# First rows of an attention kernel moved alone, an unread product beside each first max tile, six banks and a closing chain in halves

## The chip, the cores and the metric

One core of a Trainium2 chip runs the kernel; seven other cores are idle. The metric is the device time of one execution in microseconds (us). Before the change it is 460.35 us, the median of three runs (457.63 to 461.05).

The core has five engines with queues of their own: TensorE (PE; its weight loads are listed as PEld), VectorE (DVE), ScalarE (ACT), GpSimd (POOL) and SyncE (SP). SP and ACT issue the DMA transfers here. Engines wait for each other through semaphores, and each engine takes its instructions in order.

## The reference, cut to what matters

For 8 images of 512 tokens and 128 channels, attention with 16 heads of 8 channels and a relative position bias, plus a gated feed-forward part, both on the layer-normalised input:

```python
xn = layernorm(x)
a  = layernorm(xn) * ln_g + ln_b
q, k, v = split_heads(a @ w_qkv + b_qkv)                  # 16 heads, 8 channels each
scores = q @ k.T * 8 ** -0.5 + bias(i - j)                # bias = sinusoids(i - j) @ w_rel
attn = softmax(scores) @ v
r  = sigmoid(mix(xn, mu_r) @ W_r.T)                       # mix: with the token before
kv = relu(mix(xn, mu_k) @ W_k.T) ** 2 @ W_v.T
out = x + (attn @ w_out + b_out) + r * kv
```

## The kernel before, in words

**Tiles.** Heads form four groups of four. A tile is 128 x 512: 128 queries of one head against all keys (a max tile, whose row maxima give the shift of the softmax) or 128 keys against all queries (a score tile, on which the exponential is taken). Each image has 64 max tiles and 64 score tiles, in 16 steps of four and four. Query and key operands `Q` and `K` hold rows of 24 products of split (high and low) numbers and 24 rows for the bias; even heads lie in partitions 0 to 49, odd heads in partitions 64 to 113. So a max tile uses 48 rows of one half of the array (L558, `max_tile_of`), a score tile 50 rows (L572, `score_tile_of`).

**Who does what.** PE makes a max tile into one of three banks `max_ps`, DVE reduces it (L806, `reduce_tile`) and frees the bank; six steps later (`LEAD = 6`) PE makes the score tile into one of three banks `sc_ps`, ACT takes its exponential into `probs` (L646), and PE multiplies four of them with `V` into `av_ps` (L584, `av`, once in a step). When a group's 16 max tiles are reduced, DVE splits the maxima into two parts (L818, L820), PE transposes them (`m0` to `m3`, L532), ACT copies them out (L713), and SP loads them into rows 48 and 49 of `Q` (`load_m`). One more bank, `sh_ps`, is shared by the small products: transposes of the normalised input (`xaT`, `xnT`), `q`, `k`, `v`, `r`, `kf`, `kv`, the heads' output (`o0` to `o3`) and the output product (`out`). `PLAN` says after which tile of which step each of them stands; `take_bank` makes each wait until the one before has been read.

**Through HBM.** The rows of `Q` and `K` stand in another layout than PE makes them, so `q` and `k` are written to `scratch` (L294, `write_part`) and loaded back group by group (L286, `load_rows`, `load_slab`); `rel_scratch` does the same for the bias once.

**Start.** Before the first step there are 24 max tiles (four times `LEAD`) of image 0. Ahead of them DVE computes the statistics of all images, `q` and `k` of image 0 are made, written and loaded, and PE runs transposes that nobody reads (`keep_warm`, L590). Between the 24 tiles PE makes `v`, `r`, `kf`, `m0` and `kv` of image 0 (`between`). All parts of all heads are written in two transfers for each of `rel`, `q` and `k`; only then is group 0 loaded.

**Order.** The body is written three times: the first image, a hardware loop over images 1 to 6, and the last. Each body runs 16 steps; in it the next image's small products are made, its rows written and loaded, and its first 24 max tiles computed. In the last body the last six steps have no max tiles. After it: one more `av`, ACT copies `av_ps` to `o_raw` (L657), PE transposes it (L484), DVE divides by the sums (L842, L845), PE transposes (L484), ACT copies to `oT` (L706), PE makes the output product (L489), DVE adds the residual (L829), SP stores.

## Time and profile before

| | us |
|---|---|
| median of three runs | 460.35 (457.63 to 461.05) |
| the profiled execution | 460.65 |
| its span, first to last instruction | 458.4 |
| PE busy | 425.4 (93% of the span) |
| DVE busy | 357.8 (78%) |
| ACT busy | 329.7 (72%) |
| POOL busy | 182.5 (40%) |
| mean granted clock of PE | 0.95 of full |

The profiled execution lies 0.30 us over the median. Busy shares are means over the span; a PE that is listed as busy at half its clock does half the work, so the line of the granted clock is read beside them. "Idle before, releaser" behind a group says how long the engine had been idle and which instruction's end let it go on. In the chain of waits each piece is the work that what follows it waited for.

### The profile page before, as it was taken

The page shows a single profiled execution, that of the slowest core. Times are in us where ns is not written, and L with a number is a line of the kernel's source. Part 1 is how long each engine was busy: PE and PEld are TensorE (multiplying, and loading weights), DVE is VectorE, ACT ScalarE, POOL GpSimd, SP SyncE. Part 2 cuts the span into 40 slices and gives each one's busy share as a digit, 9 for nine tenths or more (in the row PEclk, how much of TensorE's full clock was granted, in tenths as well). Part 3 has the DMA queues.
Part 4 walks back from the last instruction along what each step waited for, and adds up shares of the span by engine and source line. Part 5 has one row for each costly group of instructions (what it writes and reads, how often), then busy time and mean ns, then how long its engine had stood idle before and what let it go on. Part 6 is the DMA issues. An engine that isn't in the chain of part 4 may idle for free.

```text
span 458.4 us, 9575 instructions
## 1 busy us (share of the span) xinstructions
PE 425.4 (93%) x2566; PEld 184.1 (40%) x2566; DVE 357.8 (78%) x688; ACT 329.7 (72%) x644; POOL 182.5 (40%) x303
## 2 busy tenths in 40 slices
PE   5578999999999999999999999999999999988984
PEld 3444433344434434443434333443444443423322
DVE  6846688888888798889888888879888888889511
ACT  2110587778878888788778888888878877877771
POOL 3536235425715453444615571545344461231000
PEclk9955599999999999999999999999999999999995
DMA  8970024113422153212611342215321261111000
GB/s 228 310 196 4 0 83 163 47 44 114 143 93 83 61 181 122 82 59 76 206 59 61 109 146 96 81 61 182 121 82 59 76 205 58 62 52 51 3 23 23
DMA packets 32508, 44.75 MB, mean 98 GB/s; under 512 B 5409, under 2 KB 12961, under 8 KB 32491
## 3 DMA queue, kind: packets, MB, share of 16 engines
q1 hardware_dynamic: 31667, 43.43, 29.5%
q10 hardware_dynamic: 824, 1.12, 0.7%
q8 instruction: 8, 0.13, 0.1%
q14 instruction: 9, 0.07, 0.1%
HBM read 20.12 MB, written 23.04 MB: 94 GB/s over the span
## 4 chain that ended last, share of the span: by engine, by line
PE 83%; DVE 9%; DMA 3%; issue 2%; ACT 2%; SPq 0%; ACTq 0%; DVEq 0%
PE max_ps L558 31%; PE av_ps L584 28%; PE sh_ps L489 9%; PE sc_ps L572 6%; DVE maxima L806 6%; PE sh_ps L496 5%; PE sh_ps L484 3%; PE sh_ps L532 2%; DMA scratch<-parts_k 1%; ACT probs L646 1%; DMA K<-scratch 1%; DVE stats L761 1%; DMA x_all<-x 1%; DMA o_scratch<-o_raw 1%; DVE xn_tok L795 1%
## 5 line engine op out<-in xcount | busy, mean ns | idle before, releaser
L806 DVE TENSOR_REDUCE maxima<-max_ps 128x1 f32<-128x512 f32 x512 | 322.0, 684 | 67.2 <-PE max_ps L558 66.2
L646 ACT ACTIVATE probs<-sc_ps 128x512 f32<-128x512 f32 x512 | 276.4, 604 | 63.1 <-PE sc_ps L572 60.9
L558 PE MATMUL max_ps<-K,Q 48*128 48x512 f32 x512 | 196.4, 466 | 13.5 <-DVE maxima L806 7.8
L572 PE MATMUL sc_ps<-Q,K 50*128 50x512 f32 x512 | 191.4, 454 | 1.0 <-ACT probs L646 0.9
L558 PEld LDWEIGHTS max_ps<-K,Q 48*128 48x128 f32 x512 | 85.9, 191 | 143.1 <-DVE maxima L806 122.2
L584 PE MATMUL av_ps<-probs,V 128*32 128x512 f32 x1024 | 138.1, 611 | 0.7 <-ACT probs L646 0.7
L572 PEld LDWEIGHTS sc_ps<-Q,K 50*128 50x128 f32 x512 | 84.0, 186 | 11.4 <-ACT probs L646 7.8
L939 POOL TENSOR_TENSOR V<-v_stage,row_sb 128x32 f32<-128x32 f32 x128 | 27.9, 253 | 68.8 <-PE av_ps L584 51.2
L584 PEld LDWEIGHTS av_ps<-probs,V 128*32 128x32 f32 x1024 | 20.4, 108 | 34.2 <-ACT probs L646 25.8
L893 POOL TENSOR_SCALAR res<-res_next 128x512 f32<-128x512 f32 x8 | 5.0, 621 | 51.9 <-issue 51.9
L657 ACT COPY o_raw<-av_ps 128x512 f32<-128x512 f32 x32 | 18.8, 588 | 9.3 <-PE av_ps L584 5.7
L978 POOL TENSOR_TENSOR kact<-relu 128x512 f32<-128x512 f32 x8 | 8.3, 1041 | 40.5 <-ACT relu L692 40.5
L496 PE MATMUL sh_ps<-xaT,w_sb 128*128 128x256 f32 (+1 forms) x58 | 21.5, 454 | 0.5 <-ACT xaT L670 0.5
L713 ACT CAST nm_rows<-sh_ps 32x128 fp32r<-32x128 f32 x32 | 8.2, 255 | 12.0 <-PE sh_ps L532 11.7
L954 POOL TENSOR_SCALAR mix_a<-xnT,c_sb 128x512 f32<-128x512 f32 x16 | 11.1, 696 | 13.5 <-ACT xnT L665 11.9
L893 POOL TENSOR_SCALAR parts_k<-full_k 128x512 fp32r<-128x512 f32 x7 | 4.3, 621 | 29.4 <-ACT full_k L678 29.4
L532 PEld LDWEIGHTS sh_ps<-idf,maxima 128*32 128x32 f32 x32 | 3.1, 96 | 28.4 <-issue 11.2
L999 POOL TENSOR_TENSOR oT<-oC,invC 128x512 f32<-128x512 f32 x7 | 8.9, 1278 | 13.2 <-DMA invC<-inv_scratch 13.2
L532 PE MATMUL sh_ps<-idf,maxima 128*32 128x128 f32 x32 | 9.2, 286 | 5.3 <-DVE maxima L820 4.2
L697 ACT COPY v_stage<-sh_ps 128x512 f32<-128x512 f32 x8 | 4.8, 601 | 12.2 <-PE sh_ps L489 12.2
L496 PEld LDWEIGHTS sh_ps<-xaT,w_sb 128*128 128x128 f32 x58 | 9.0, 196 | 11.0 <-issue 11.0
L829 DVE TENSOR_TENSOR y_sb<-sh_ps,res 128x512 f32<-128x512 f32 x8 | 5.5, 684 | 9.6 <-PE sh_ps L489 9.6
(81 smaller groups left out, 336.6 us busy)
## 6 DMA issues: line engine op xcount, KB each, us to landing
o_scratch<-o_raw SPq DMA_DIRECT2D x28, 256.0 KB, 2.1
Q<-scratch SPq DMA_DIRECT2D x64, 96.0 KB
K<-scratch SPq DMA_DIRECT2D x62, 96.0 KB
scratch<-parts_q SPq DMA_DIRECT2D x8, 512.0 KB, 2.7
scratch<-parts_k SPq DMA_DIRECT2D x7, 512.0 KB, 2.7
scratch<-parts_q SPq DMA_DIRECT2D x8, 256.0 KB, 2.9
out<-y_sb SPq DMA_DIRECT2D x8, 256.0 KB, 2.4
scratch<-parts_k SPq DMA_DIRECT2D x7, 256.0 KB, 3.0
```

What stands on the lines that cost most here:

```text
L484: last = nc.tensor.transpose(sh_ps[:, j * P:(j + 1) * P], src[:, j * P:(j + 1) * P], idf[:, :])
L489: last = nc.tensor.matmul(sh_ps[:, j * P:(j + 1) * P], lhs[:, j * P:(j + 1) * P], w_sb[:, w, :], start=True, stop=True)
L496: last = nc.tensor.matmul(sh_ps[:, tokens], w_sb[:, w, :], rhs[:, tokens], start=True, stop=True)
L532: nc.tensor.transpose(sh_m, maxima[:, g % 2, 1].rearrange("p h a c -> p (h a c)").bitcast(fp32), idf[:, :]).then_inc(m_made, 1)
L558: nc.tensor.matmul(max_ps[:, bank(tile), :], Q[part, head // 2, i * P:(i + 1) * P], K[part, head // 2, :], start=True, stop=True).then_inc ...
L572: nc.tensor.matmul(sc_ps[:, bank(4 * s + i), :], K[part, head // 2, kt * P:(kt + 1) * P], Q[part, head // 2, :], start=True, stop=True).th ...
L584: last = nc.tensor.matmul(av_ps[VW * hg:VW * (hg + 1), :], V[:, kt, 4 * g + hg, :], probs[:, (4 * s + i) % RING, :], start=kt == 0, stop=k ...
L646: nc.scalar.activation(probs[:, (4 * s + i) % RING, :], sc_ps[:, bank(4 * s + i), :], ACT.Exp, scale=SCALE).then_inc(probs_ready, 1)
L657: nc.scalar.copy(o_raw[:, :], av_ps[:, :]).then_inc(o_raw_ready, 1)
L806: nc.vector.tensor_reduce(maxima[:, g % 2, 0, hg % 2, 0, col:col + 1].bitcast(fp32), max_ps[:, bank(tile), :], AX.X, ALU.max, negate=True) ...
L939: last = nc.gpsimd.tensor_tensor(V[:, j, 4 * g:4 * g + 4, 0:HD], v_stage[:, j, cols_of].rearrange("p (h d) -> p h d", d=HD), row_sb[:, 0, ...
L954: nc.gpsimd.tensor_scalar(mix_a[:, :], xnT[:, 1:], c_sb[:, mu:mu + 1], 0.0, ALU.mult, ALU.add)
```

## The change

1. **First rows alone.** `write_heads` writes the rows of chosen heads, in one transfer for each half of the partitions. The rows of the first four heads (group 0, `FIRST`) of `rel`, `q` and `k` are written and loaded first; the other heads' rows (`OTHERS`) are written when group 0 has landed, and groups 1 to 3 are loaded after that. The late images of `x` (4 to 7) are loaded at the end of SP's opening instead of at its start, and the later weights near the start.
2. **Statistics.** DVE takes the first parts of `q` and `k` before the statistics of images 1 to 3; those of images 4 to 7 move into steps 3, 4, 7, 8 and 11 of the first body (`late_statistics`), and the rest of their normalisation factors to the end of POOL's first body (`newton_later`).
3. **Unread products.** Behind each of the 24 first max tiles PE makes the same product of the head in the other half of the partitions, into a bank that nobody reads then. 52 unread transposes stand where 40 were; `r`, `kf` and `kv` stand earlier between the tiles, and POOL's order follows.
4. **End.** The last 24 score tiles go round six banks, three of `sc_ps` and three of `max_ps`. The closing chain runs in two halves of 256 tokens, in banks of its own.

```diff
@@ first rows, on SP (ACT does the same for k)
+        def write_heads(eng, tensor, src, of, part, heads, signal):
+            slots = [a for a, which in enumerate(of) if which == part]
...
+            for p in range(2):
+                channels = slice(HALF * p + HD * heads.start, HALF * p + HD * heads.stop)
+                eng.dma_start(by_channel[channels, slots[0]:slots[-1] + 1:step, :],
...
+        FIRST, OTHERS = slice(0, 2), slice(2, H2)
-            write_part(sp, scratch[0], parts[0], Q_PARTS, 1, scratch_written[0])
+            write_heads(sp, scratch[0], parts[0], Q_PARTS, 1, FIRST, first_written[0])
...
+            load_rows(sp, Q, 0, scratch[0], FIRST, slab_loaded[0])
+            sp.wait_ge(slab_loaded[0], 64)
+            for part in range(2):
+                write_heads(sp, rel_scratch, rel_parts, Q_PARTS, part, OTHERS, other_rel_written)
+            for part in range(2):
+                write_heads(sp, scratch[0], parts[0], Q_PARTS, part, OTHERS, others_written[0])
...
@@ unread products, on PE
+            def unread(tile, parity):
+                g, i = tile // 16, tile % 16 // 4
+                pair = 2 * g + MAX_HEADS[tile % 4] // 2
+                part = slice(HALF * parity, HALF * parity + KMAX)
+                nc.tensor.matmul((av_ps[:, :], sc_ps[:, 2, :])[parity], Q[part, pair, i * P:(i + 1) * P], K[part, pair, :], start=True, stop=True)
-            keep_warm(40)
+            keep_warm(52)
-            between = {2: "v", 6: "r", 10: "kf", 16: "m0", 20: "kv"}
+            between = {2: "v", 5: "r", 8: "kf", 13: "kv", 16: "m0"}
             for t in range(4 * LEAD):
                 max_tile_of(t, 0)
+                beside(t)
@@ statistics, on DVE
+LATE_STEPS = (3, 4, 7, 8, 11)
+            def late_statistics(step):
+                if step in LATE_STEPS:
+                    n = LATE_STEPS.index(step)
...
+                    if n < B - EARLY:
+                        raw_statistics([EARLY + n])
+                    else:
+                        statistics(range(EARLY, B))
+                        dve.sem_inc(later_stats, 1)
@@ the last 24 score tiles and the end
+DRAIN = 4 * (STEPS - LEAD)
+DRAIN_BANKS = (1, 3, 2, 5, 0, 4)
+                n = drain_bank(tile)
+                return sc_ps[:, n, :] if n < 3 else max_ps[:, n - 3, :]
...
+                elif tile >= DRAIN + len(DRAIN_BANKS):
+                    pe.wait_ge(probs_ready, n - len(DRAIN_BANKS) + 1)
...
-            for name in ("o3", "onT", "out"):
-                use(name, B - 1)
+            halves = [slice(2 * h, 2 * h + 2) for h in range(2)]
+            for h, blocks in enumerate(halves):
+                pe.wait_ge(tail_raw_ready, h + 1)
+                for n, j in enumerate(range(TB)[blocks]):
+                    last = nc.tensor.transpose(max_ps[:, h, n * P:(n + 1) * P], o_raw[:, j * P:(j + 1) * P], idf[:, :])
+                last.then_inc(tail_made, 1)
...
```

How the order of instructions moves, at three places. A row names the line, the operation, its output and inputs, the shape, and what it waits for; a row that only repeats the one above it is left out.

PE from the last unread transposes to the second small product; before:

```order
L590 MATMUL av_ps<-idf 128x128 x40
L558 MATMUL max_ps<-K,Q 128x512 [waits slab0_loaded,krel0_loaded,weights_loaded,qrel0_loaded,rel_full_ready,parts_k_ready]
L558 MATMUL max_ps<-K,Q 128x512 x2
L489 MATMUL sh_ps<-w_sb,xaT 128x128 [waits xnT_ready]
L489 MATMUL sh_ps<-w_sb,xaT 128x128 x3
L558 MATMUL max_ps<-K,Q 128x512 [waits rows_maxed] x4
L489 MATMUL sh_ps<-w_sb,xrT 128x128 [waits xr_ready,v_staged]
```

and in the change (L607 is the max tile, L652 the unread product):

```order
L660 MATMUL av_ps<-idf 128x128 x52
L607 MATMUL max_ps<-K,Q 128x512 [waits slab0_loaded,krel0_loaded,weights_loaded,qrel0_loaded,rel_full_ready,parts_k_ready]
L652 MATMUL av_ps<-K,Q 128x512
L607 MATMUL max_ps<-K,Q 128x512
L652 MATMUL sc_ps<-K,Q 128x512
L541 MATMUL sh_ps<-w_sb,xaT 128x128 [waits xnT_ready]
L541 MATMUL sh_ps<-w_sb,xaT 128x128 x3
L607 MATMUL max_ps<-K,Q 128x512 [waits rows_maxed]
L652 MATMUL sc_ps<-K,Q 128x512
L541 MATMUL sh_ps<-w_sb,xrT 128x128 [waits xr_ready,v_staged]
```

An unread product stands behind each max tile and waits for nothing of its own, and `r` comes one tile earlier.

SP from the low part of `q` to the loads of group 1 (shapes: partitions x slots x tokens); before:

```order
L294 DMA scratch<-parts_q 128x512 [waits parts_q_ready]
L398 DMA w_sb<-weights 128x640
L286 DMA Q<-rel_scratch 24x2x512 [waits rel_written]
L286 DMA Q<-scratch 24x2x512 [waits scratch_q_written]
L286 DMA Q<-scratch 24x2x512 [waits scratch_k_written]
L286 DMA K<-scratch 24x2x512 x2
L384 DMA K<-kr_sb 26x6x512 x2
L286 DMA Q<-rel_scratch 24x6x512 x2
```

and in the change:

```order
L330 DMA scratch<-parts_q 16x512 [waits parts_q_ready]
L313 DMA Q<-rel_scratch 24x2x512 [waits first_rel_written]
L313 DMA Q<-scratch 24x2x512 [waits first_q_written]
L330 DMA rel_scratch<-rel_parts 48x2x512 [waits slab0_loaded]
L330 DMA rel_scratch<-rel_parts 48x512 x2
L330 DMA scratch<-parts_q 48x2x512 x2
L330 DMA scratch<-parts_q 48x512 x2
L424 DMA K<-kr_sb 26x2x512 x2
L313 DMA Q<-rel_scratch 24x2x512 [waits other_rel_written]
L313 DMA Q<-scratch 24x2x512 [waits others_k_written,others_q_written]
L313 DMA K<-scratch 24x2x512 x2
L424 DMA K<-kr_sb 26x4x512 x2
```

Before group 0 is loaded, a quarter of the rows is written instead of all; the loads of group 1 now stand behind eight more writes on SP.

DVE in the first body, from the maxima of group 1; before:

```order
L820 TENSOR_REDUCE maxima<-maxima 128x2x8 [waits m_high]
L806 TENSOR_REDUCE maxima<-max_ps 128x1 [waits max_tile] x16
L818 TENSOR_REDUCE maxima<-maxima 128x2x8 [waits m_made,rows_maxed]
L820 TENSOR_REDUCE maxima<-maxima 128x2x8 [waits m_high]
L806 TENSOR_REDUCE maxima<-max_ps 128x1 [waits max_tile] x16
```

and in the change:

```order
L913 TENSOR_REDUCE maxima<-maxima 128x2x8 [waits m_high]
L899 TENSOR_REDUCE maxima<-max_ps 128x1 [waits max_tile] x5
L854 BN_STATS stats<-x_all 128x6 [waits x_late_loaded]
L854 BN_STATS stats<-x_all 128x6 x3
L899 TENSOR_REDUCE maxima<-max_ps 128x1 [waits max_tile] x4
L854 BN_STATS stats<-x_all 128x6 x4
L899 TENSOR_REDUCE maxima<-max_ps 128x1 [waits max_tile] x7
```

Statistics that stood ahead of all reduces stand between those of steps 3 and 4, and in the same way in steps 7, 8 and 11.

## Rows read from the trace of the kernel before

**Rows 1.** The page: granted PE clock (tenths of full) in 40 slices of 11.46 us.

```profile
PEclk9955599999999999999999999999999999999995
```

**Rows 2.** Stretches (us): busy time of each engine (instructions), PE clock, DMA share, GB/s.

```profile
15.00:20.00 5.00, 4.19 (x39) 3.95 (x37) 4.93 (x44) 0.59 (x1) 3.72 (x5) 1.00 0.94 342
...
20.00:25.00 5.00, 0.21 (x2) 0.24 (x3) 1.65 (x3) 0.00 (x0) 3.97 (x11) 0.81 0.75 201
...
25.00:30.00 5.00, 4.64 (x15) 2.82 (x15) 3.14 (x6) 0.59 (x1) 1.84 (x8) 0.50 0.79 181
...
57.00:58.00 1.00, 1.00 (x4) 0.26 (x3) 0.93 (x3) 0.74 (x2) 0.00 (x0) 0.88 0.00 0
...
446.00:446.50 0.50, 0.10 (x4) 0.10 (x8) 0.00 (x0) 0.35 (x1) 0.00 (x0) 0.87 0.00 0
```

**Rows 3.** The chain of waits, first 25 us: start, duration (us), what.

```profile
11.14 2.33 DVE stats L761 x12
...
14.80 5.32 DMA scratch<-parts_k
...
20.80 3.64 DMA K<-scratch
```

**Rows 4.** Timeline of PE: start, duration, line, operation, count, [idle before, releaser].

```profile
6.43 2.39 PE L590 MATMUL av_ps<-idf 128*128 128x128 f32 x10
...
14.66 4.53 PE L590 MATMUL av_ps<-idf 128*128 128x128 f32 x40
...
24.79 1.19 PE L558 MATMUL max_ps<-K,Q 48*128 48x512 f32 x3 [5.60 <-DMA K<-scratch]
...
25.91 2.07 PE L489 MATMUL sh_ps<-w_sb,xaT 128*128 128x128 f32 x8
```

**Rows 5.** Timeline of DVE, the opening.

```profile
14.70 3.17 DVE L761 BATCH_NORM_STATS2 stats<-x_all 128x6 f32<-128x128 f32 x16
...
17.90 1.96 DVE L775 BATCH_NORM_AGGREGATE moments<-stats 128x2 f32<-128x6 f32 x28
...
20.43 1.25 DVE L782 TENSOR_SCALAR lny<-lnw 128x56 int32<-128x56 int32 x1
...
33.05 2.48 DVE L806 TENSOR_REDUCE maxima<-max_ps 128x1 f32<-128x512 f32 x4 [1.82 <-PE max_ps L558]
...
46.44 2.48 DVE L806 TENSOR_REDUCE maxima<-max_ps 128x1 f32<-128x512 f32 x4 [1.82 <-PE max_ps L558]
```

**Rows 6.** Timeline of PE, the first steps of the first body.

```profile
47.18 0.79 PE L558 MATMUL max_ps<-K,Q 48*128 48x512 f32 x1 [0.36 <-DVE maxima L806]
...
47.18 0.79 PE L572 MATMUL sc_ps<-Q,K 50*128 50x512 f32 x1
...
53.55 1.93 PE L584 MATMUL av_ps<-probs,V 128*32 128x512 f32 x8
...
59.01 1.07 PE L584 MATMUL av_ps<-probs,V 128*32 128x512 f32 x8
```

**Rows 7.** Timeline of DVE, one step of the first body at full clock.

```profile
63.49 2.58 DVE L806 TENSOR_REDUCE maxima<-max_ps 128x1 f32<-128x512 f32 x4 [0.37 <-PE max_ps L558]
```

**Rows 8.** The page: a DMA issue, KB each, us from issue to landing.

```profile
o_scratch<-o_raw SPq DMA_DIRECT2D x28, 256.0 KB, 2.1
```

**Rows 9.** Timeline of all engines, the last 15 us.

```profile
443.14 2.06 ACT L646 ACTIVATE probs<-sc_ps 128x512 f32<-128x512 f32 x4 [0.53 <-PE sc_ps L572]
...
446.40 1.93 PE L584 MATMUL av_ps<-probs,V 128*32 128x512 f32 x8 [0.69 <-ACT probs L646]
...
448.40 0.59 ACT L657 COPY o_raw<-av_ps 128x512 f32<-128x512 f32 x1 [2.05 <-PE av_ps L584]
...
449.13 1.09 PE L484 MATMUL sh_ps<-idf,o_raw 128*128 128x128 f32 x4 [0.80 <-ACT o_raw L657]
...
452.84 2.05 PE L489 MATMUL sh_ps<-w_sb,oT 128*128 128x128 f32 x8 [0.77 <-ACT oT L706]
...
454.93 0.69 DVE L829 TENSOR_TENSOR y_sb<-sh_ps,res 128x512 f32<-128x512 f32 x1 [4.08 <-PE sh_ps L489]
```

More of the change, by code:

```diff
@@ L76, in since_bank, with drain_bank @@
     return back
+DRAIN = 4 * (STEPS - LEAD)
+DRAIN_BANKS = (1, 3, 2, 5, 0, 4)
+def drain_bank(tile):
+    return DRAIN_BANKS[(tile - DRAIN) % len(DRAIN_BANKS)]
 def rows_of(head, count):
@@ L162, in build, with score_ps @@
         sh_m = sh_ps[0:32, 0:P]
+        def score_ps(tile, b):
+            if isinstance(b, int) and b == B - 1 and tile >= DRAIN:
+                n = drain_bank(tile)
+                return sc_ps[:, n, :] if n < 3 else max_ps[:, n - 3, :]
+            return sc_ps[:, bank(tile), :]
         def product_of(n, b):
@@ L404, in _ @@
+            sp.wait_ge(other_rel_written, 64)
+            load_rows(sp, Q, KREL, rel_scratch, second, qrel_loaded[1])
+            for n in range(2):
+                sp.wait_ge(others_written[n], 64)
             load_slab(1)
[L405 to L406 removed]
+            load_krel(last_groups, krel_loaded[2])
+            load_rows(sp, Q, KREL, rel_scratch, last_groups, qrel_loaded[2])
+            load_m(0, 0)
@@ L453, in _ @@
             bodies(sp, body)
-            store(B - 1)
-            sp.wait_ge(y_stored, 16 * B)
+            for h in range(2):
+                sp.wait_ge(tail_y_ready, h + 1)
+                blocks = slice(2 * h, 2 * h + 2)
+                sp.dma_start(out[B - 1].rearrange("(j p) c -> p j c", p=P)[:, blocks], y_sb[:, blocks]).then_inc(y_stored, 16)
+            sp.wait_ge(y_stored, 16 * (B + 1))
         @block.tensor
@@ L1060, in body @@
                     place_v(2, b + 1)
+                if kind == "first":
+                    newton_later(range(EARLY, B), 1)
             bodies(pool, body)
```

169 lines of the change are left out of this document (112 added, 57 removed).

## The prediction

> **What bounds the kernel now.** I read the line of the granted clock first, because a busy PE says little without it. It is full nearly everywhere, but half in the slices from about 23 to 57 us and in the last one [rows 1]. The steady middle, where PE is busy 93% of the span at full clock, is not touched by the change; so everything is decided in the first 62 us and the last 15. Next I read the stretches. From 15 to 20 us PE runs unread transposes at full clock; from 20 to 25 it is busy 0.21 of 5 us, and a mean clock of 0.81 there means that it fell at 20 + 0.62 x 5 = 23.1 us, before the first max tile at 24.79; the mean of 0.88 in 57 to 58 puts its return at 57.2 [rows 2, 4]. The chain of waits says what the first max tile waited for: 2.33 us of statistics on DVE ahead of the low parts, then 5.32 us of writing `k`, then 3.64 us of loading it [rows 3]. In the opening at half clock a small product takes PE 2.07 us [rows 4], more than DVE needs for three banks, so DVE makes four reduces in 2.48 us and then waits 1.82 for PE [rows 5]: 4.30 us for four tiles, where DVE alone would need 2.48. At the end ACT makes four exponentials in 2.06 us and then waits 0.53 for a score tile, and after the last of them everything stands in one line from 446.40 to 455.62 [rows 9].
>
> The profiled execution took 460.65 us; the sum is made against it, and it lies 0.30 over the median of 460.35.
>
> **First rows alone.** DVE's 2.33 us of statistics no longer stand ahead of the low parts; I count 0.4 us for the write's start, as it now comes in more pieces and ACT's copy of `k` is next to be late (ends: 0 and 2.33). The write starts near 14.4 instead of 14.80. A transfer of 256 KB lands 2.1 us after its issue where the queues are quiet [rows 8]; the pieces are 64 KB and less, and the 1 MB of late images and three quarters of the rows are out of the way. So landing near 16.5, two load issues (0.45), 2.1 again, and the 0.35 that lie between the end of the load (24.44) and the first max tile: 19.4. The 52 transposes at 4.53 / 40 = 0.113 us last 5.9 us and end near 19.7 [rows 4]. I take **20.2** for the first max tile, half a us above, since pieces share a queue; with landings as slow as before it would be 23.5 [rows 3]. Gain **4.6** (1.3 to 5.1).
>
> **Clock at the first max tile.** With that PE idles half a us instead of 5.60 [rows 4], so it starts at full clock. That transposes hold it, rows show: ten of them from 6.43 took 0.24 us each, the forty from 14.66 took 0.113, so the clock rose while PE ran nearly nothing else, and stayed 1.00 [rows 2, 4]. The Trainium skill, "TensorE: Matmul & The Clock Gate", section "Part 4: PE-mode transpose", says that a transpose "doesn't count as PE-busy the same way" and that full clock doesn't engage for it; by that the opening would begin at half clock, which is the first rival below. The trace disagrees with it here.
>
> **Opening.** At full clock a small product takes about 1.0 us, less than the 1.9 that DVE needs for three banks, so DVE is the bound: 24 reduces at 0.62 (2.48 / 4) are 14.9, plus 0.6 for the first tile and 0.4 for the split of the maxima. The unread product costs nothing as long as it runs in the other half of the array: the max tile and the score tile at 47.18 lie in different halves, start together and both take 0.79 [rows 6]. Without that cover it would cost 0.2 us each at full clock, still inside DVE's 0.62. I add 1.4 for waits that come up. The rows of groups 1 to 3 are 3 x 0.75 x 768 KB = 1.73 MB, 5 us at 342 GB/s; group 1's loads (0.78 MB) then take 4.3 us at the 181 GB/s of such loads [rows 2]: about 30.5, where DVE would be ready for tile 16 at 20.2 + 0.5 + 14 x 0.62 = 29.4. That is 1.0; `kv`, which now comes at tile 13, waits on POOL's square, 0.4 (ends for both: 0 and 3.5). So 17.3 us, against 24.79 to 48.3 before (the third of the four reduces from 46.44 is the 24th [rows 5]), 23.5. Gain **6.2** (4 to 7.6).
>
> **First steps of the body.** At half clock the way from the first score tile to the first `av` was 6.37 us and to the second 5.46 more [rows 6]; a step at full clock is 2.58 + 0.37 = 2.95 [rows 7]. That is 2.5 us lost in the second and, with 4.6 for the first at full clock, 1.8 in the first: 4.3 in all. Whether this comes back hangs on tiles 14 to 23, where PE has little between DVE's reduces: `kv` is behind it, and only pairs of products at a pitch of 0.62 are left. The nearest row is the end: there the clock fell at 446.4, in a stretch in which PE still made four score tiles and an `av` every 2.60 us and no idle time was longer than 0.69 [rows 2, 9]. I therefore take it that the clock falls once more around the first step and comes back some steps later, as at 57.2: gain **0.8** of the 4.3, the `m0` load that queues behind group 2's bias rows included (ends: -1 and 4.3). The Trainium skill, same page, section "Why this matters for your kernels", names idle gaps between bursts of matmuls as what lowers the clock. By that rule it would not fall here, and the sum would be the second rival; the fall at 446.4 without such a gap speaks against it.
>
> **Late statistics.** They leave a stretch in which DVE had nothing else to do, so nothing is gained there. In the first body, four times 3.17 / 4 = 0.79 us and once (21.68 - 17.90) x 16 / 28 = 2.2 us [rows 5] fall on a DVE that idles 0.37 in a step [rows 7]. PE makes the next max tiles only when banks come free; three banks allow DVE about one reduce (0.65) of delay. With both covers the cost is 0.4 for the two pairs of steps and 1.2 for step 11; with neither it is 5.4. Step 11 has no small product in the first body, so PE has little else to do there, and I take **2.8 lost**.
>
> **Last score tiles.** ACT's wait of 0.53 in a step goes where PE has only one `av` and four score tiles to make; in the three steps with a further small product PE has about that much work of its own. Of the six steps that is three and a half gaps of 0.53, **1.9** (ends: 0, and 6 x 0.53 = 3.2). What is late next is ACT.
>
> **Closing chain.** The last `av` ran at half clock, 1.93 against 1.07 [rows 6, 9]; with PE denser before it I take full clock: 0.9. From 448.40 to 455.62 are 7.22 us. In halves the first copy (0.59) counts whole and the other 6.63 us half, if every stage halves: 3.9; with fixed parts that don't halve and the clock at half, near 4.9. I take 4.4, **2.8** less. The last store has half the bytes, 0.3. Together **4.0** (2 to 4.8).
>
> **Sum.** -4.6 - 6.2 - 0.8 + 2.8 - 1.9 - 4.0 = -14.7: 460.65 - 14.7 = **446.0 us**.
>
> **Rivals.**
> - *The change doesn't do what it says: the clock is half through the opening all the same.* For it: a load that lands 2 us later leaves a gap as before, and the opening then ran 32 us at half clock although PE was busy 4.64 of 5 us [rows 2]. Against: with the unread products each max tile there uses both halves. The opening then keeps 4.30 us for four tiles, and the body its loss: 460.65 - 4.6 + 2.8 - 1.9 - 4.0 = 453.0. Chance 0.13.
> - *The clock doesn't fall at all before the end.* 3.5 more come back: 442.5. For it: twice as many products as before between the reduces. Against: the fall at 446.4. Chance 0.22.
> - *Rows come late.* Landings as slow as before (first max tile at 23.3, 3.1 lost) and 3.5 instead of 1.4 of waits at tile 16, with 1 for `m0`: 452.2. For it: twelve writes ahead of group 0 where six stood, and 181 GB/s in such loads. Against: the queues are far emptier from 10 to 20 us. Chance 0.09.
> - *Slower: the unread products run in line, at half clock.* Then each costs PE 1.19 / 3 = 0.4 to 0.79 us [rows 4, 6], 24 of them 9.6 to 19 less 6 x 0.36 of waits for DVE: 7.4 to 16.8. 460.65 - 4.6 + 7.4 + 2.8 - 5.9 = 460.4, up to 469.8; from 0.4 us each it outweighs all gains. Against: the pair at 47.18, which start together. Chance 0.03.
>
> **Numbers.** My forecast has 0.50; 0.03 is left for what I don't see. The range runs from the second rival with its own bounds, 440, to the first, 453: it leaves out the slower case, part of the late rows and tails. A change of 1% (4.6 us) is about what a measurement of this kernel can tell from none. Faster than 455.7 hold all cases but the last and the worst of the late rows: 0.92; within 1%: 0.05; slower: 0.03.
>
> **What would show it.** Right: a first max tile at 20 to 21 us with the clock at 1.0; reduces of the opening one behind the other at 0.62; the last of the 24 near 37.5; a clock that falls near the first step and is back some steps later; DVE's waits for PE gone in steps 3, 4, 7, 8 and 11, with PE waiting for reduces in 11; ACT without waits in the last steps; under 5 us from the last `av` to the last addition. Wrong: the clock half at the first max tile; pairs of max and unread products that start one after the other; a gap of over 2 us before tile 16; a first body (first to sixteenth `av`) that is over 3 us longer than late statistics can explain.

## The result, and the profile after

The changed kernel takes **454.33 us** (median of four runs, 453.61 to 454.78), the kernel before 459.99 beside it; the ratio is **0.9883**, 95% interval 0.9841 to 0.9924. The forecast was 446.0 with a range of 440 to 453: the sign is right, the gain is 5.7 us and not 14.7. The profiled execution took 454.65 with a span of 452.87 (before 458.42). Some executions of a kernel run in a slower state at a lower granted clock; all medians and ratios from here on are of the others.

The line of the clock on the page, which answers to [rows 1], 40 slices of 11.3 us:

```profile
PEclk9965799789999999999999999999999999999999
```

Half speed no longer begins at 23 us; it begins in the third slice, fills the fourth and ends in the fifth, about two slices' worth around 40 us. The last slice is full now, and there is a new dent in the eighth and ninth. The stretches around these places (columns as in [rows 2]):

```profile
20.00:25.00 5.00, 3.33 (x23) 2.38 (x24) 3.77 (x6) 0.58 (x1) 3.97 (x14) 1.00 0.77 198
25.00:30.00 5.00, 5.00 (x22) 2.44 (x20) 2.10 (x4) 1.19 (x2) 3.34 (x4) 0.62 0.66 190
...
50.00:51.00 1.00, 1.00 (x6) 0.48 (x4) 0.93 (x4) 1.00 (x3) 0.00 (x0) 0.97 0.00 0
...
84.00:85.00 1.00, 0.90 (x8) 0.31 (x6) 1.00 (x3) 0.82 (x2) 0.00 (x0) 0.60 0.54 182
94.00:95.00 1.00, 0.96 (x5) 0.41 (x4) 0.71 (x3) 0.54 (x2) 1.00 (x2) 0.78 0.02 8
```

A mean of 0.62 in 25 to 30 us puts the fall at 26.2 (1.2 us full, the rest half), 0.97 puts the return near 50.1; 0.60 and 0.78 put a second fall at 84.2 and its end near 94.4.

The chain of waits, from the write of `k` on (start, duration, what); it answers to [rows 3]:

```profile
14.36 2.62 DMA scratch<-parts_k
...
17.57 2.29 DMA K<-scratch
...
20.76 1.76 ACTq L330
22.52 0.03 issue
22.55 1.40 ACTq L330
23.95 0.04 issue
23.99 0.59 ACT v_stage L784
24.59 0.04 issue
24.63 1.16 PE sh_ps L541 x8
```

The write takes half of what it took (2.62 for 5.32) and the load about two thirds (2.29 for 3.64), but a new piece stands behind them: ACT issues the writes of the other heads' `k` (L330) and only then copies `v`, for which PE waits. The timeline of ACT has the four writes in one row:

```profile
19.88 4.07 ACTq L330 DMA_DIRECT2D scratch<-parts_k  x4
```

The timeline of PE shows what that wait is worth, and that of DVE what half clock does in the opening and what the last piece of statistics does (PE first, then DVE):

```profile
20.21 0.46 PE L607 MATMUL max_ps<-K,Q 48*128 48x512 f32 x1 [0.90 <-DMA K<-scratch]
20.22 0.50 PE L652 MATMUL av_ps<-K,Q 48*128 48x512 f32 x1
...
24.63 1.16 PE L541 MATMUL sh_ps<-w_sb,xrT 128*128 128x128 f32 x8 [1.46 <-ACT v_stage L784]
...
40.82 0.79 PE L631 MATMUL sc_ps<-Q,K 50*128 50x512 f32 x1
...
80.47 1.06 PE L643 MATMUL av_ps<-probs,V 128*32 128x512 f32 x8
...
83.06 0.49 PE L607 MATMUL max_ps<-K,Q 48*128 48x512 f32 x1 [1.09 <-DVE maxima L899]
...
84.98 1.93 PE L643 MATMUL av_ps<-probs,V 128*32 128x512 f32 x8
...
90.29 1.93 PE L643 MATMUL av_ps<-probs,V 128*32 128x512 f32 x8
...
95.85 1.07 PE L643 MATMUL av_ps<-probs,V 128*32 128x512 f32 x8
```

```profile
29.78 3.08 DVE L899 TENSOR_REDUCE maxima<-max_ps 128x1 f32<-128x512 f32 x5 [1.64 <-PE max_ps L607]
...
34.68 1.29 DVE L899 TENSOR_REDUCE maxima<-max_ps 128x1 f32<-128x512 f32 x2 [1.82 <-PE max_ps L607]
...
80.50 1.16 DVE L868 BATCH_NORM_AGGREGATE moments<-stats 128x2 f32<-128x6 f32 x16
...
82.31 3.68 DVE L899 TENSOR_REDUCE maxima<-max_ps 128x1 f32<-128x512 f32 x6 [0.15 <-DVE lny L875]
```

The first max tile stands at 20.21, the unread product starts 0.01 us behind it, the first score tile comes at 40.82 instead of 47.18 [rows 6]. In between, at half clock, DVE waits 1.64 and 1.82 us for PE, as it did in the kernel before [rows 5]. At 80.5 DVE makes no reduce for 1.8 us, PE then waits 1.09, and 1.1 us later its clock is half for 10.2 us: the next two `av` take 1.93 each. In the kernel before, the `av` of the same steps stand so:

```profile
86.72 1.07 PE L584 MATMUL av_ps<-probs,V 128*32 128x512 f32 x8
...
96.25 1.07 PE L584 MATMUL av_ps<-probs,V 128*32 128x512 f32 x8
```

The first of these two comes at 80.47 in the change, 6.25 earlier; the second at 95.85, 0.40 earlier. So nearly all that the beginning won is gone 15 us later. At the end (it answers to [rows 9]):

```profile
438.62 1.06 PE L643 MATMUL av_ps<-probs,V 128*32 128x512 f32 x8
...
442.97 1.07 PE L643 MATMUL av_ps<-probs,V 128*32 128x512 f32 x8 [0.45 <-ACT probs L733]
...
445.15 1.06 PE L643 MATMUL av_ps<-probs,V 128*32 128x512 f32 x8 [0.69 <-ACT probs L733]
446.29 0.65 ACT L840 COPY o_raw<-av_ps 128x256 f32<-128x256 f32 x2 [1.19 <-PE av_ps L643]
...
446.71 0.71 PE L708 MATMUL max_ps<-idf,o_raw 128*128 128x128 f32 x4 [0.49 <-ACT o_raw L840]
...
449.99 0.42 DVE L1004 TENSOR_TENSOR y_sb<-sc_ps,res 128x256 f32<-128x256 f32 x1
```

The clock stays full, a step without further products takes 2.18 us instead of 2.60 (two steps, 438.62 to 442.97, are 4.35), and from the first copy to the last addition are 446.29 to 450.41, 4.12 where 7.22 stood. Put beside each other, the two traces give (gain in us, from the same instruction in both):

| piece | forecast | traces |
|---|---|---|
| to the first max tile | 4.6 | 24.79 - 20.21 = 4.58 |
| opening, to the first score tile | 6.2 | 6.36 - 4.58 = 1.78 |
| first steps, to the second `av` (59.01, 52.29) | 0.8 | 6.72 - 6.36 = 0.36 |
| late statistics, steps 3 to 11 | -2.8 | 0.40 - 6.72 = -6.32 |
| the middle, to the `av` at 424.45 (before 424.64) | 0 | 0.19 - 0.40 = -0.21 |
| last score tiles, to the last `av` | 1.9 | 1.25 - 0.19 = 1.06 |
| last `av` and closing chain, to the end of the span | 4.0 | 12.02 - 7.72 = 4.30 |
| sum | 14.7 | 5.55 |

### The profile page after: what moved, and what is told of

It reads as the page before. It is cut to its first block, busy times and chain, and to the rows that moved or that the text cites. A ratio compares the mean times of both kernels' runs of the same rounds, so it can differ in the third digit from the quotient of the medians.

```text
span 452.9 us, 9688 instructions
## 1 busy us (share of the span) xinstructions
PE 426.7 (94%) x2602; PEld 184.7 (41%) x2602; DVE 357.4 (79%) x694; ACT 330.1 (73%) x646; POOL 184.3 (41%) x315
## 4 chain that ended last, share of the span: by engine, by line
PE 85%; DVE 6%; DMA 2%; ACT 2%; issue 2%; ACTq 1%; SPq 0%; DVEq 0%
PE max_ps L607 32%; PE av_ps L643 28%; PE sh_ps L541 8%; PE sh_ps L548 5%; DVE maxima L899 5%; PE sc_ps L631 5%; PE sh_ps L536 2%; PE sh_ps L584 2%; ACTq L330 1%; ACT probs L733 1%; PE max_ps L631 1%; DMA rel_sb<-rel_in 1%; DMA o_scratch<-o_raw 1%; DMA scratch<-parts_k 1%; PE av_ps L660 1%
## 5 line engine op out<-in xcount | busy, mean ns | idle before, releaser
L733 ACT ACTIVATE probs<-sc_ps 128x512 f32<-128x512 f32 x500 | 271.3, 605 | 66.9 <-PE sc_ps L631 64.4
L607 PE MATMUL max_ps<-K,Q 48*128 48x512 f32 x512 | 198.9, 465 | 7.9 <-DVE maxima L899 6.9
L607 PEld LDWEIGHTS max_ps<-K,Q 48*128 48x128 f32 x512 | 87.9, 191 | 139.0 <-DVE maxima L899 119.3
L643 PEld LDWEIGHTS av_ps<-probs,V 128*32 128x32 f32 x1024 | 20.4, 108 | 35.9 <-ACT probs L733 27.3
L796 ACT CAST nm_rows<-sh_ps 32x128 fp32r<-32x128 f32 x32 | 8.1, 254 | 10.2 <-PE sh_ps L584 9.9
L1012 POOL TENSOR_SCALAR parts_q<-full_q 128x512 fp32r<-128x512 f32 x7 | 4.3, 618 | 22.8 <-ACT full_q L765 22.8
L541 PE MATMUL sh_ps<-w_sb,xrT 128*128 128x128 f32 x64 | 12.1, 319 | 1.5 <-ACT v_stage L784 1.5
```

The costliest lines, as they stand in the source:

```text
L541: last = nc.tensor.matmul(sh_ps[:, j * P:(j + 1) * P], lhs[:, j * P:(j + 1) * P], w_sb[:, w, :], start=True, stop=True)
L607: nc.tensor.matmul(max_ps[:, bank(tile), :], Q[part, head // 2, i * P:(i + 1) * P], K[part, head // 2, :], start=True, stop=True).then_inc ...
L643: last = nc.tensor.matmul(av_ps[VW * hg:VW * (hg + 1), :], V[:, kt, 4 * g + hg, :], probs[:, (4 * s + i) % RING, :], start=kt == 0, stop=k ...
L733: nc.scalar.activation(probs[:, (4 * s + i) % RING, :], score_ps(4 * s + i, b), ACT.Exp, scale=SCALE).then_inc(probs_ready, 1)
L1012: return nc.gpsimd.tensor_scalar(dst, src, 1.0, 0.0, ALU.mult, ALU.add)
```

## The experiments

Theory A is that the late statistics eat what the beginning won, by the wait in step 11 and the clock that falls behind it. What made the clock fall in the opening was then looked for, with two theories: PE's one wait for ACT's copy of `v`, or too little work for PE between DVE's reduces, whatever ACT does. Places in time are read from one profiled execution of each kernel. The kernel before, beside the others, had medians from 457.87 to 460.22, so two medians compare to about 2 us; the ratios take this out.

**1. end_only.** The kernel before with the six banks and the closing chain in halves, nothing else.

```diff
 (before)
+                n = drain_bank(tile)
+                return sc_ps[:, n, :] if n < 3 else max_ps[:, n - 3, :]
...
+            halves = [slice(2 * h, 2 * h + 2) for h in range(2)]
```

> The kernel before with the end of the change alone (six banks for the last 24 score tiles, closing chain in halves). Theory A: all of the change's net gain is made at its end, because in the first body step 11 takes back what the opening gave (its lead over the kernel before is 6.7 us at the third av, 0.4 at the fourteenth, 0.2 at the last reduce). Then this kernel is as fast as the whole change: 460.0 - 5.4 = 454.6, ratio 0.988. Rival: the opening keeps a part of its lead; then this one lies at 457 or above.

455.72 us, ratio 0.9895 (0.9842 to 0.9948). The end alone gives about 1.05% of the change's 1.17%. The two intervals overlap, so the runs don't tell the net gain of all the rest from none; the traces above put it at 0.19 us (before the last score tiles).

**2. stats_spread.** The changed kernel with the late statistics in nine small pieces, one in each of steps 3 to 11.

```diff
-LATE_STEPS = (3, 4, 7, 8, 11)
+LATE_STEPS = range(3, 12)
...
+                    elif n % 2 == 0:
+                        raw_statistics([EARLY + n // 2])
+                    else:
+                        aggregate([EARLY + n // 2])
```

> The change with the late statistics cut finer: steps 3 to 11 of the first body each get one piece (four bn_stats or four bn_aggr, the three factor operations at step 11), so that step 11 holds 0.5 us instead of 1.8. Theory A: the 1.09 us for which PE waited at step 11 made the clock fall at 84.2 for 10.2 us, and that took 4.0 of the 5.9 us lost there. Without the wait the clock stays at 1.0 and the time is 454.3 - 5.5 = 448.8. Rival B: only DVE's own time counts and the clock falls there anyway: 454.3 - 1.3 = 453.0.

449.06 us, ratio 0.9771 (0.9713 to 0.983). The stretch of the second fall, in this kernel:

```profile
84.00:85.00 1.00, 1.00 (x10) 0.28 (x4) 1.00 (x2) 0.60 (x2) 0.03 (x1) 1.00 0.70 213
```

Full clock, and no second fall anywhere: 5.3 us come back although DVE does the same work. The cost lay in its lump (the 1.8 us in one step), not in its sum.

**3. no_unread.** The changed kernel without the unread products.

```diff
-                beside(t)
```

> The change without its 24 unread products; all else the same. Theory C: they keep the clock up for the first six tiles; without them it falls at about 23 instead of 26.2 and stays half to the first body's third step as before, so the opening is 1 to 2 us longer: 455.5 to 456.5. Rival D: they change nothing, the clock falls at 26.2 after PE's wait of 1.46 us for ACT, and the time is 454.3 within 0.5.

453.49 us, ratio 0.9843 (0.9801 to 0.9886): no difference from 454.33 that stands clear of the intervals. One unread product beside each max tile does nothing that can be measured; the clock fell at 27.2 instead of 26.2. Behind the same wait of 1.09 us in step 11 it was half for 3.4 us here, not 10.2.

**4. before_wait.** The kernel before, with 24 needless aggregations on DVE in step 11 of the first body: the lump without the rest.

```diff
+                        if kind == "first" and s == 11 and i == 0:
+                            for n in range(24):
+                                nc.vector.bn_aggr(spare[:, n, :], stats[:, n // TB, n % TB, :])
```

> The kernel before with 24 more bn_aggr on DVE (1.74 us, into a tile that nobody reads) behind the first reduce of step 11 of the first body: the change's wait put into a kernel that has none of its other parts. Theory A: PE waits about 1 us there, the clock falls a few us later and stays half for 3 to 10 us: 460.0 + 1.5 + (1.4 to 4) = 463 to 466. Rival B: DVE's time alone, 461.5, the clock at 1.0 throughout the body.

461.82 us beside 459.83, ratio 1.0038 (0.9988 to 1.0089). DVE's piece, PE's wait and the clock:

```profile
86.06 1.69 DVE L886 BATCH_NORM_AGGREGATE spare<-stats 128x2 f32<-128x6 f32 x24
```

```profile
88.38 0.50 PE L559 MATMUL max_ps<-K,Q 48*128 48x512 f32 x1 [0.84 <-DVE maxima L807]
```

```profile
90.00:91.00 1.00, 1.00 (x10) 0.16 (x8) 1.00 (x3) 0.74 (x2) 0.00 (x0) 0.61 0.51 170
```

The clock falls behind a wait of 0.84 us here too, for 3.4 us only. The mechanism is seen; in time it stays inside the interval.

**5. groups.** stats_spread, with the rows of groups 1, 2 and 3 written and loaded one group after the other, so that ACT's four writes ahead of `v` hold a third of the bytes; SP writes the `k` of groups 2 and 3.

```diff
+            for g in range(1, G):
+                pairs = slice(2 * g, 2 * g + 2)
...
+                for n in range(2):
+                    sp.wait_ge(others_written[n], 64 * g)
+                load_slab(g)
```

> The finer statistics of the run stats_spread, and each of groups 1 to 3 written and loaded by itself in its turn, k's rows of groups 2 and 3 by SP, so that ACT issues four small writes (about 1.6 us) instead of four that took 4.07 and held back the copy of v. Theory E: PE's 1.46 us of waiting for that copy is why the clock fell at 26.2; without it tiles 3 to 13 run at 0.62 each at full clock, tile 16 is near 30 instead of 34.9, and the time is 3 to 5 us below stats_spread: about 444.5. Rival F: the clock falls in the same stretch all the same because PE has too little between DVE's reduces; then only the wait itself is gained, 1 to 1.5 us: about 447.5.

453.84 us, ratio 0.9863 (0.9802 to 0.9923): a miss. The wait for ACT was gone and the clock held to 35.7, but the `m0` load now stood behind group 2's loads, and PE idled 4.37 us for it ahead of the first score tile at 43.18.

**6. groups_m0**, the same with `m0` loaded ahead of group 2's loads (`load_m(0, 0)` behind its writes).

> The run groups with the load of the first maxima (m0) put right behind group 2's writes on SP instead of behind its loads. In groups PE idled 4.37 us before the first score tile for it, which stood behind all of group 2 on SP. If that queue was the only fault (theory E), the first score tile comes at about 39 instead of 43.2 and the time is 453.8 - 4.3 = 449.5, or less if the clock then comes back earlier: 447 to 449.5. If the fall of the clock at 35.7 (tiles 17 to 23 with nothing between the reduces) takes the gain (rival F), it is level with stats_spread, 449.

455.57 us, ratio 0.9913 (0.9875 to 0.9951): a miss again. The first score tile came at 38.51, but (SP, DVE, PE):

```profile
52.41 0.88 SPq L459 DMA_DIRECT2D x_all<-x  x1
```

```profile
59.89 0.87 DVE L855 BATCH_NORM_STATS2 stats<-x_all 128x6 f32<-128x128 f32 x4 [6.54 <-DMA x_all<-x]
```

```profile
61.41 0.79 PE L608 MATMUL max_ps<-K,Q 48*128 48x512 f32 x1 [6.42 <-DVE maxima L905]
```

The load of the late images is the last thing on SP; DVE waits for it in step 3, all reduces queue behind that wait, and PE waits for the reduces. The clock falls once more.

**7. groups_even**, the same with the small products behind tiles 2, 6, 10, 16, 19, and **8. groups_even_plain**, that without the unread products.

```diff
-            between = {2: "v", 5: "r", 8: "kf", 13: "kv", 16: "m0"}
+            between = {2: "v", 6: "r", 10: "kf", 16: "m0", 19: "kv"}
```

> groups_m0 with the small products spread over the 24 tiles (v, r, kf, m0, kv behind tiles 2, 6, 10, 16, 19), so that PE has work between the reduces of tiles 17 to 23 too. Theory G: the clock falls because PE does too little there, so with kv in that stretch it falls later or not at all: 2 to 4 us below groups_m0, about 445.5. Rival: kv's place is of no account, as its 1.1 us is little against 4.5 us of reduces: level with groups_m0.

> groups_even without the 24 unread products. Theory C: where nothing else interrupts PE, the unread products hold the clock; without them it falls before tile 16 and the time is 2 to 4 us longer than groups_even. Rival D, as no_unread showed for the change itself: level with groups_even within 0.7 us.

455.82 (0.9926, 0.9896 to 0.9955) and 455.51 us (0.9898, 0.9859 to 0.9937). The clock held to 38.5 with the unread products and to 31.6 without, but in both PE then idled behind the load of the late images in step 3 (7.0 and 5.3 us), and the times are the same.

**9. groups_x**, groups_even with that load ahead of group 3's writes, and **10. groups_x_plain**, without the unread products.

> Of groups_even one line moves: the load of the late images is issued right behind group 2's rows, ahead of group 3's writes. Theory A (groups_even lost its time in one place, DVE's wait for the late images in step 3 with the 7.0 us of PE idle and the fall of the clock behind it): the first score tile stays near 37.7 us, PE has no idle time over 2 us behind it, the clock is half from about 38 to 46 us and nowhere in steps 2 to 12; first score tile 3.2 us earlier than in stats_spread, so 449.1 - 3.2 = 446 us (444 to 447.5). Rival W (another wait takes its place: group 3's rows now land later, or DVE, which has no idle time left in these steps, gives the lead back): 448.5 us or more, with an idle time of PE of over 2 us before a max tile of group 3, or leads over stats_spread that shrink from av to av.

> groups_x without the unread products in the opening. Theory U (with rows and small products in turn, the unread products are what holds the clock from about 31 to 38 us): the clock falls near 31.6 us and comes back near 48.7, the second av is 2 us later than in groups_x, and the time 2 us longer: 448 us (447 to 449). Theory D (they change nothing that lasts, as no_unread showed for the kernel as it came): the same as groups_x within 0.7 us.

454.77 (0.9921, 0.9889 to 0.9953) and 454.64 us (0.9893, 0.9836 to 0.9951): both misses. DVE's long wait is gone from groups_x, but its clock fell at 33.7 and came back only at 71.2; in groups_x_plain PE idled 5.17 us at 54.9 for the rows of maxima of the next group, whose load stands on SP too. The two equal each other, as in experiment 3. Why the clock took that long to return, with PE listed as busy, stays open. The trace of groups_x is of a long execution (457.54 us, mean clock 0.959); most others took 453.6 to 455.3 at 0.972 to 0.985, so less of them ran at half clock.

**11. v_first.** stats_spread with ACT's copy of `v` ahead of its four writes.

```diff
+            read_out("v", 0)
             for part in range(2):
                 write_heads(act, scratch[1], parts[1], K_PARTS, part, OTHERS, others_written[1])
-            for name in ("v", "r", "kf", "kv", "m0"):
+            for name in ("r", "kf", "kv", "m0"):
```

> Of stats_spread one thing moves: ACT's copy of v stands ahead of its four writes of the other heads' k. Theory V (the clock falls at 26.2 us because PE idles 1.5 us for that copy): the product that multiplies by xrT follows without a wait, and the clock stays full to 30 us or longer; group 1's k is then written some 2 us later, so the gain in time is small: 447 to 449 us. Rival P (it falls because PE has little to do between DVE's reduces, whatever ACT does): the clock falls within 1.5 us of 26.2 all the same and the time is that of stats_spread, 449 us, or up to 2 us over it for the later rows.

447.55 us, ratio 0.9786 (0.9717 to 0.9855), as stats_spread. The wait only moved to the next product that needs ACT:

```profile
26.90 1.73 PE L548 MATMUL sh_ps<-xkT,w_sb 128*128 128x512 f32 x2 [1.77 <-ACT th L774]
```

The clock fell at 27.3, behind that wait. So this one doesn't tell the two theories apart. (The traced execution took 454.74 us, far above the median; no size is taken from it.)

**12. no_transposes.** stats_spread without the 52 transposes.

```diff
-            keep_warm(52)
```

> stats_spread without the 52 transposes ahead of the first max tile. Theory T (the transposes hold the clock): PE idles from about 13.5 us, the clock is half at the first max tile, ten tiles then take 4.30 us for four where 2.48 were needed, 4.5 us more, of which the half clock from 26 to 50 us, that both have, gives some back: 451 to 453.5 us. Rival S (transposes don't count, and the clock is full at the first max tile for another reason): the clock is full to about 26 us as before and the time 449 us.

452.04 us, ratio 0.9835 (0.9789 to 0.9881), 3.0 more than with them, though the two intervals overlap. The clock is clear:

```profile
15.00:18.00 3.00, 0.00 (x0) 0.00 (x0) 2.90 (x23) 0.59 (x1) 1.79 (x3) 0.99 0.55 148
18.00:20.00 2.00, 0.00 (x0) 0.00 (x0) 0.91 (x1) 0.00 (x0) 1.79 (x3) 0.50 0.49 166
```

Without them PE idles 6.53 us ahead of the first max tile, the clock is half from 18 us on, and the first max tiles take 0.62 to 0.79 us. The transposes do hold it.

**13. k_split.** stats_spread with ACT's writes of groups 2 and 3 behind its copies of `v`, `r` and `kf`.

```diff
-                write_heads(act, scratch[1], parts[1], K_PARTS, part, OTHERS, others_written[1])
-            for name in ("v", "r", "kf", "kv", "m0"):
+                write_heads(act, scratch[1], parts[1], K_PARTS, part, SECOND, others_written[1])
+            for name in ("v", "r", "kf"):
                 read_out(name, 0)
+            for part in range(2):
+                write_heads(act, scratch[1], parts[1], K_PARTS, part, LAST, last_k_written)
...
```

> stats_spread, with ACT's four writes of the other heads' k cut in two: those of group 1 stay where they were, those of groups 2 and 3 come behind ACT's copies of v, r and kf; SP's order stays. Theory V (in the opening the clock falls behind the one wait for ACT, which stands behind these writes): no idle time of PE over 1 us between the first max tile at 20 us and tile 16, clock full to 31 us or longer, tile 16 at 32 instead of 34.7, first score tile near 37.5 instead of 40.65, time 449.1 less 2 to 3.5: 446 to 447 us. Rival P (PE has too little to do between DVE's reduces whatever ACT does): the clock falls near 26 to 28 us all the same and the time is 449 (448.3 to 450).

448.07 us, ratio 0.9767 (0.973 to 0.9804), not to be told from stats_spread. The stretch of the fall, which puts it at 29.9, and the timeline of PE around it:

```profile
29.00:30.00 1.00, 0.59 (x6) 0.52 (x5) 1.00 (x3) 0.00 (x0) 1.00 (x3) 0.95 0.79 213
```

```profile
28.01 0.50 PE L609 MATMUL max_ps<-K,Q 48*128 48x512 f32 x1 [0.25 <-DVE maxima L910]
...
29.51 1.69 PE L543 MATMUL sh_ps<-w_sb,kact 128*128 128x128 f32 x8 [0.41 <-POOL kact L1116]
...
34.14 0.79 PE L609 MATMUL max_ps<-K,Q 48*128 48x512 f32 x1 [1.79 <-DMA K<-scratch]
```

No idle time between the first max tile and 29.9 is longer than 0.41 us, and it falls all the same, 3.9 us later than in stats_spread (26.0). So the wait for ACT isn't needed for the fall; by these two traces it only brings it forward.

**14. k_split_fill** and **15. spread_fill**: k_split and stats_spread with two unread transposes behind each max tile.

```diff
                 beside(t)
+                keep_warm(2)
```

> k_split with two unread transposes behind each of the 24 max tiles of the opening. Theory F (with the wait gone, only the little work between the reduces lowers the clock; two transposes of 0.113 us fit into the 0.62 of a reduce): full clock through the opening and the first steps, first score tile near 37, the second step without the loss at half clock, 2 to 4 us less than k_split: 443 us (442 to 445). Rival N (transposes don't hold it there, or it falls for another wait, and they then cost 0.24 us each on a PE that is the bound): 447 to 452 us, clock half somewhere between 28 and 50 us.

> stats_spread with two unread transposes behind each of the 24 max tiles, ACT's writes left as they are. Theory V (the one wait for ACT makes the clock fall): PE still idles some 1.4 us for the copy of v, the clock falls at 26 us as before, and the transposes then cost 0.24 us each on a PE that is the bound at half clock, up to 18 x 2 x 0.24 = 8.6 us, of which an earlier return of the clock may give some back: 450 to 457 us. Theory P (little work between the reduces): the clock holds, first score tile near 37.5: 445 to 447 us.

448.27 (0.977, 0.9731 to 0.9808) and 448.24 us (0.9789, 0.9737 to 0.9841). In both traces the clock is full from about 10 us to the end, and no time is won. (One of spread_fill's six executions had a mean clock of 0.985 and took 453.96.) In spread_fill:

```profile
20.16 0.47 PE L607 MATMUL max_ps<-K,Q 48*128 48x512 f32 x1 [0.70 <-DMA K<-scratch]
...
20.59 0.44 PE L660 MATMUL av_ps<-idf 128*128 128x128 f32 x2
20.96 0.49 PE L607 MATMUL max_ps<-K,Q 48*128 48x512 f32 x1
```

A tile with its two transposes takes 0.80 us, more than DVE's 0.62, so PE becomes the bound: the first score tile comes at 43.3.

**16. k_split_double** and **17. spread_double**: the unread product made twice instead.

```diff
                 beside(t)
+                beside(t)
```

> k_split with the unread product beside each max tile of the opening made twice. It runs in the half of the array that the max tile leaves free, so a tile then takes PE some 0.43 us, less than the 0.62 of DVE's reduce, where two transposes took it 0.80. Theory F (what the clock needs here is PE work between the reduces, and the price of the transposes was all that took the gain away): clock full through the opening and the first steps, tile 16 at 32 to 33 us and not 36.8, first score tile near 38 and not 43.6, and so 448.3 less 5: 443 us (442 to 445). Rival H (the second product isn't enough, the clock falls as in k_split): 447.5 to 449, clock half from about 30 us.

> stats_spread with the unread product made twice beside each max tile, ACT's writes left as they are. Theory F: the clock holds although PE still waits for ACT's copy of v some 1.4 us; first score tile near 39, 1 us behind k_split_double: 444 us (443 to 446). Rival V (the wait for ACT still makes it fall): clock half from about 26 us, 448.5 to 450 us.

447.96 (0.9756, 0.9713 to 0.9799) and **443.61 us** (443.43 to 443.97; ratio 0.969, 0.9666 to 0.9713), the best version. In spread_double the page's line of the clock, and PE:

```profile
PEclk9999999999999999999999999999999999999999
```

```profile
24.71 1.16 PE L541 MATMUL sh_ps<-w_sb,xrT 128*128 128x128 f32 x8 [0.58 <-ACT v_stage L785]
...
38.10 0.50 PE L631 MATMUL sc_ps<-Q,K 50*128 50x512 f32 x1
```

Full throughout, the first score tile 2.55 us ahead of stats_spread (40.65) and the first two steps at full clock. PE's wait for ACT's copy is shorter too, 0.58 where stats_spread has 1.57, because PE is longer at the tiles ahead of it; but k_split's was 0.37, and its clock fell. In k_split_double group 1's rows came later, PE idled 2.01 us for them at 32.9, and the clock fell at 35.5; in one of its six executions it didn't (mean clock 1.00), and that one took 443.25.

**18. double.** The changed kernel with the second unread product alone.

> The changed kernel with the unread product made twice beside each max tile of the opening, and nothing else: the late statistics stay in steps 3, 4, 7, 8 and 11. Theory A (two separate losses, the clock in the opening and the piece of statistics in step 11): clock full to step 11, first score tile near 38 instead of 40.8, and 5.5 us gained, as stats_spread gained from the same edit (449.06 to 443.61): 454.3 - 5.5 = 449 us (448 to 450), with a wait of PE for DVE in step 11 and a fall of the clock behind it. Rival B (the losses hang together, the piece in step 11 costs more where the lead is larger): 451 us or more.

447.71 us, ratio 0.9812 (0.9732 to 0.9892). PE in step 11, and the clock, in its fastest execution (444.88):

```profile
77.19 0.64 PE L607 MATMUL max_ps<-K,Q 48*128 48x512 f32 x1 [1.08 <-DVE maxima L900]
```

```profile
75.00:80.00 5.00, 3.92 (x24) 1.22 (x16) 4.78 (x22) 2.91 (x6) 0.00 (x0) 0.74 0.25 79
```

The opening is won and the lump in step 11 still makes the clock fall, here from 77.4 to 80.8. In that execution the lump costs little (444.88 against 443.61); the others took 447.71 and 448.96, with mean clocks of 0.992 and 0.989 against 0.996. Within these spreads the two losses are separate:

| median, us | statistics in five pieces | in nine |
|---|---|---|
| one unread product | 454.33 | 449.06 |
| two | 447.71 | 443.61 |

By the ratios the statistics in nine pieces give 1.1 to 1.2% and the second product 0.7 to 0.8%.

## Why the prediction was wrong, point by point

**First rows: right, to the tenth by luck.** The forecast said 20.2, and it is 20.21: the write starts at 14.36, lands in 2.62, the load in 2.29. Both were put at 2.1, which gave 19.4; the 0.8 that I put on top happened to cover the rest. The clock is full there, and the transposes hold it, as argued from [rows 4]; experiment 12 shows it. The Trainium skill, "TensorE: Matmul & The Clock Gate", section "Part 4: PE-mode transpose", has it that a transpose doesn't count as PE-busy in the same way; the 0.50 without them against 1.00 with them disagrees.

**Opening: the step that failed first.** It gave 17.3 us on the ground that DVE is the bound at 0.62 a tile, with the clock full once the first max tile had it. That held for six tiles. I had counted waits for group 1's rows and for `kv` and left out ACT's own queue, where the four writes of the other heads' `k` now stand ahead of the copy of `v`: they take 4.07 us of ACT's time at 19.88, `v` is copied behind them, and PE idles 1.46 us. And I took full clock as given. With DVE as the bound, PE has too little left in this opening to keep it: it fell at 29.9 even without a wait over 0.41 us (experiment 13), and it held when PE got a second product in the idle half (17) or two transposes (14, 15). A wait can still end it: with the second product the clock fell behind one of 2.01 us (16). So the first rival's mechanism, half clock for part of the opening, is what happened, with the fall at 26 us and not from the start; the second rival, no fall at all (442.5 us), is what spread_double comes near, with one product more and the statistics spread.

The second product is worth 5.5 us by the medians (449.06 to 443.61), 3.7 by the ratios. The traces show 2.87 us up to the first score tile (20.72 us from the first max tile in stats_spread, 17.85 in spread_double) and 3.36 in the two steps behind it (11.45 against 8.09). That second loss was in the forecast already. Of the 4.4 us by which the opening fell short, 2.8 come back with the second product (20.61 us in the change against 17.85): the clock, and part of the wait for ACT. The other 1.7 are missing at full clock too. There DVE waits for PE between its reduces for 3.2 us in all (0.59, 1.22, 0.52, 0.55 and 0.29), where the forecast had 1.4, and group 1's rows, forecast for 30.5, are waited for up to 33.25.

The Trainium skill, same page, section "Why this matters for your kernels", names idle gaps between bursts as what lowers the clock. The prediction set the fall at 446.4 against it; the falls at 29.9 in k_split and at 90.2 in experiment 4, behind idle times of 0.41 and 0.84 us, say so again: long gaps aren't needed.

**Late statistics: the step that failed second.** I priced them as DVE time less two covers, 2.8 us. The four raw pieces cost 0.47 us together, near the 0.4 forecast. The piece in step 11 cost 5.85 where 2.4 were left of the 2.8: the wait of 1.09 is in the size I expected, but I never asked what such a wait does to the clock, which was half for 10.2 us behind it. The 6.32 in all lie even beyond the 5.4 that I gave for no cover at all. The price isn't fixed by the wait: in no_unread and double the same lump made waits of 1.09 and 1.08, the clock was half for 3.4 us, and the leads over the kernel before shrank by 3.05 and 2.58. Spread over nine steps, the same work costs 1.2 us: in stats_spread the lead over the kernel before is 59.01 - 52.10 = 6.9 us at the second `av` and 96.25 - 90.54 = 5.7 at the one behind step 11's piece.

Taken together: the traces gain 5.55 us where 14.7 were forecast. Of the 9.15 between them the opening makes 4.42, the late statistics 3.52, the last score tiles 0.84, and all other terms 0.37.

**First steps:** 0.36 against 0.8, in the bounds; the clock was half there, as forecast, only it had fallen already in the opening. **Last score tiles:** 1.06 against 1.9. I gave ACT's gap back in three and a half steps; it is gone in two (2.60 to 2.18), and two of the steps with a small product gain only a tenth each (2.60 to 2.49). **Closing chain:** 4.30 against 4.0, and the clock stays full for it, as assumed. Experiment 1 shows the two together as about 4.5.

**Unread products:** they run beside the max tile and cost nothing, as said; but one of them buys nothing either (experiments 3, 8 and 10).

## What to carry to other kernels

Price a wait on TensorE by what the clock does behind it, not by its length: late statistics with a lump of 1.8 us on VectorE in one step cost 6.32 us here, and the same work in nine pieces, one in a step, 1.2. Give such a price a wide range: the same lump cost 2.58 to 5.85 us, as the clock stayed half for 3.4 or 10.2. Where another engine is the bound, unread products in the idle half of the array can keep the clock (experiments 17 and 18), if there are enough of them and they cost less than the bound's own pace; look at the pace of a tile before and after, not at one product's time. When transfers are cut up and issued later, list what the issuing engine has behind them: here a copy that TensorE waited for.

## What was not expected of the hardware

- Two transposes that take 0.113 us each in a run cost 0.50 us between max tiles (a tile's pace went from 0.30 to 0.80 us), while a second product in the other half costs less: spread_double's first three tiles start at 20.25, 20.56 and 21.29, 0.52 a tile.
- Four transfers of 3/4 of `k` held ACT 4.07 us just to be issued. Four of a third of that held it 1.91 in experiment 5, where SP's writes beside them were cut to a third as well, but 2.98 in experiment 13, where SP's were whole; so the bytes alone don't set it.
- The half clock that began in the opening ended after 23.9 us in stats_spread, where PE is listed with 1.04 us of idle time in 35 to 40 us, and after 37.5 in groups_x, where PE is listed as busy nearly without a break; what decides the return was not found. Behind a wait of about 1.1 us in step 11 it ended after 10.2 us in the change and after 3.4 in no_unread and double.
